# The order of scores, maxima and value products in two attention layers, their masks, and GpSimd's preparations

## The edit

`plan` no longer picks the unit that could start first. Every E unit of task k gets a due time, in VectorE time of the maxima issued so far: the E units of task k are spread evenly from 3.6 us after the end of task k's maxima to 3.6 us after the end of task k+1's. T stands after the first unit of the next task's maxima, where it stood after the second. V units come two at a time. In a masked unit the mask products come ahead of the scores, and where a unit holds two pairs of heads one mask product covers both. GpSimd's preparations (biases, expert shares, binarised weights) and ScalarE's `sizes_of` stand at the end of the first projection; they stood between the tasks of the first attention.

```diff
-LEAD = 0.4
+ROWS_AFTER = 3.6
+VALUES_TOGETHER = 2
...
+def maximum_cost(layer, qc, i):
+    _, _, per, _, _, keys = maximum_units(layer, qc)[i]
+    return 2 * per * keys / 0.96e3 + 0.15
...
+        seen += sum(maximum_cost(layer, qc, i) for _, _, i in units)
+        ends.append(seen + ROWS_AFTER)
         if k:
-            units.insert(2, ("T", k - 1))
+            units.insert(1, ("T", k - 1))
...
+        count, done = sum(map(len, parts)), 0
+        for n, units in enumerate(parts):
+            for i in range(len(units)):
+                second.append(("E", k, n, i))
+                due["E", k, n, i] = ends[k] + (ends[k + 1] - ends[k]) * done / count
+                done += 1
...
-        if s[3] == 0 and len(values) > 1:
-            delayed.append(values.pop(0))
+        if s[3] == 0 and len(values) > VALUES_TOGETHER:
+            for _ in range(VALUES_TOGETHER):
+                delayed.append(values.pop(0))
...
-        at, which = min(options)
-        s = (second, first)[which].pop(0)
+        s = second[0] if second else None
+        if s is None or first and s[0] == "E" and due[s] > seen:
+            s = first.pop(0)
+        else:
+            second.pop(0)
...
+    def add_masks(s, per, width, here, table):
+        columns = here.stop - here.start
+        for part in range(2):
+            for half in range(2):
+                at = slice(ROWS * half, ROWS * half + ROWS)
+                nc.tensor.matmul(psum[:, slot_bank(s) + half, 0:per * width].rearrange("p (a c) -> p a c", a=per)[:, :, here],
+                                 t["eyes"][at, part],
+                                 table[at, part:part + 1, 0:columns].to_broadcast([ROWS, per, columns]),
+                                 start=part == 0, stop=False, skip_group_check=True)
...
+                if masked:
+                    add_masks(s, per, keys, slice(keys - masked_keys(layer), keys), t["later_keys"][layer])
                 for a in range(a0, a0 + per):
...
-                                                start=True, stop=not masked, skip_group_check=True)
-                    for part in range(2 * masked):
-                        for half in range(2):
-                            last = nc.tensor.matmul(places[half][:, keys - masked_keys(layer):], t["eyes"][halves[half], part],
-                                                    t["later_keys"][layer][halves[half], part],
-                                                    start=False, stop=part == 1, skip_group_check=True)
+                                                start=not masked, stop=True, skip_group_check=True)
...
             nc.gpsimd.memset(val[:], 1.0).then_inc(ones_set, 1)
+            for step in (prepare_biases, prepare_shares, prepare_binary):
+                step(pool)
...
-            t["prepare"](pool, k)
```

More of the change, by code:

```diff
@@ L146, in retired_by @@
     return ({0: 2, 1: 2} if layer == 0 else {1: 2, 2: 2, 0: 1}).get(i)
+def maximum_cost(layer, qc, i):
+    _, _, per, _, _, keys = maximum_units(layer, qc)[i]
+    return 2 * per * keys / 0.96e3 + 0.15
 def plan(layer):
     tasks = tasks_of(layer)
-    first, second = [], []
+    first, second, due = [], [], {}
+    seen, ends = 0.0, []
     for k, (g, qc) in enumerate(tasks):
         units = [("M", k, i) for i in range(len(maximum_units(layer, qc)))]
+        seen += sum(maximum_cost(layer, qc, i) for _, _, i in units)
+        ends.append(seen + ROWS_AFTER)
         if k:
-            units.insert(2, ("T", k - 1))
+            units.insert(1, ("T", k - 1))
         first += units + [("F", k)]
+    first.append(("T", len(tasks) - 1))
+    ends.append(ends[-1])
+    for k, (g, qc) in enumerate(tasks):
         last = k == len(tasks) - 1
-        for n, units in enumerate(score_units(layer, qc)):
-            second += [("E", k, n, i) for i in range(len(units))]
+        parts = score_units(layer, qc)
+        count, done = sum(map(len, parts)), 0
[4 more added lines that the diff above has]
+                done += 1
             second += [("V", k, n)]
@@ L165, in plan @@
                 second += {6: [("P", k, 1), ("P", k, 2)], 7: [("P", k, 3)]}.get(n, [])
-    first.append(("T", len(tasks) - 1))
     delayed, values, sums = [], [], []
@@ L178, in plan @@
             delayed.append(sums.pop(0)[0])
-        if s[3] == 0 and len(values) > 1:
-            delayed.append(values.pop(0))
-            _, k, n = delayed[-1]
-            if n == len(blocks_of(layer, tasks[k][1])) - 1:
-                sums.append((("O", k), 2))
+        if s[3] == 0 and len(values) > VALUES_TOGETHER:
+            for _ in range(VALUES_TOGETHER):
+                delayed.append(values.pop(0))
+                _, k, n = delayed[-1]
+                if n == len(blocks_of(layer, tasks[k][1])) - 1:
+                    sums.append((("O", k), 2))
     second = delayed + values + [o for o, _ in sums] + [("P", len(tasks) - 1, 0)] * layer + [("O", len(tasks) - 1)]
@@ L194, in take @@
         return slot
+    seen = 0.0
     while first or second:
[L197 to L209, removed]
-        at, which = min(options)
-        s = (second, first)[which].pop(0)
+        s = second[0] if second else None
[3 more added lines that the diff above has]
+            second.pop(0)
+        at = pe
+        if s[0] in "MET":
+            at = max(pe, min(free))
+        if s[0] == "E":
+            at = max(at, rows[s[1]])
+        if s[0] == "V":
+            at = max(pe, ready[s[1:]])
+        if s[0] == "M":
+            seen += maximum_cost(layer, tasks[s[1]][1], s[2])
         out.append(s)
@@ L684, in make_select @@
         nc.gpsimd.tensor_copy(t["ones_column"][:], t["ones_column"][:]).then_inc(select_made, 1)
-    def prepare(pool, k):
-        if k in (0, 1, 3):
-            (prepare_biases, prepare_shares, None, prepare_binary)[k](pool)
     chained = [0]
@@ L773, in scalar @@
                 leave_first(act, i)
+        if layer == 0:
+            sizes_of(act)
     def sizes_of(act):
@@ L786, in project_qkv @@
     if layer == 0:
-        t.update(sizes_of=sizes_of, prepare=prepare, position_rows=position_rows)
+        t.update(position_rows=position_rows)
     def transpose(pe, c):
@@ L955, in tensor @@
                 wait_for_slot(pe, s)
+                if masked:
+                    add_masks(s, per, keys, slice(keys - masked_keys(layer), keys), t["later_keys"][layer])
                 for a in range(a0, a0 + per):
-                    places = [psum[:, slot_bank(s) + half, (a - a0) * keys:(a - a0 + 1) * keys] for half in range(2)]
                     for half in range(2):
-                        last = nc.tensor.matmul(places[half], qT[halves[half], g, qc, a, j * P:(j + 1) * P].bitcast(F32R),
+                        last = nc.tensor.matmul(psum[:, slot_bank(s) + half, (a - a0) * keys:(a - a0 + 1) * keys],
+                                                qT[halves[half], g, qc, a, j * P:(j + 1) * P].bitcast(F32R),
                                                 kT[halves[half], g, a, k0:k0 + keys].bitcast(F32R),
-                                                start=True, stop=not masked, skip_group_check=True)
-                    for part in range(2 * masked):
-                        for half in range(2):
-                            last = nc.tensor.matmul(places[half][:, keys - masked_keys(layer):], t["eyes"][halves[half], part],
-                                                    t["later_keys"][layer][halves[half], part],
-                                                    start=False, stop=part == 1, skip_group_check=True)
+                                                start=not masked, stop=True, skip_group_check=True)
                 last.then_inc(ring_made, 1)
@@ L979, in tensor @@
                 wait_for_slot(pe, s)
+                if diagonal:
+                    add_masks(s, per, q1 - q0, slice(0, diagonal), t["earlier_queries"])
                 for a in range(a0, a0 + per):
-                    places = [psum[:, slot_bank(s) + half, (a - a0) * (q1 - q0):(a - a0 + 1) * (q1 - q0)] for half in range(2)]
                     for half in range(2):
-                        last = nc.tensor.matmul(places[half], kT[halves[half], g, a, kb * P:(kb + 1) * P].bitcast(F32R),
+                        last = nc.tensor.matmul(psum[:, slot_bank(s) + half, (a - a0) * (q1 - q0):(a - a0 + 1) * (q1 - q0)],
+                                                kT[halves[half], g, a, kb * P:(kb + 1) * P].bitcast(F32R),
                                                 qT[halves[half], g, qc, a, q0 - qc * C:q1 - qc * C].bitcast(F32R),
[L985 to L990, removed]
+                                                start=not diagonal, stop=True, skip_group_check=True)
                 last.then_inc(scores_made, 1)
@@ L1030, in scalar @@
                 nc.scalar.copy(heads[:, heads_at[k], :], accs[:, k % 2, :]).then_inc(heads_left, 1)
-                if layer == 0 and k == 2:
-                    t["sizes_of"](act)
```

## The program it belongs to

```python
x = x + _layernorm(_L0_attn_ref(_layernorm(x), ...))   # causal softmax attention
x = x + _layernorm(_L0_ffn_ref(_layernorm(x), ...))    # experts, on the first 256 tokens
x = x + _layernorm(_L1_attn_ref(_layernorm(x), ...))   # causal, with a bias by distance
x = x + _layernorm(_L1_ffn_ref(_layernorm(x), ...))    # linear, binarised weights
# in both attentions, with masked scores at -inf:
attn = softmax(scores, axis=-1)
out = einsum('bhqk,bhkd->bhqd', attn, v)
```

## Where the time went without the edit

| | |
|---|---|
| time, median of 3 runs | 467.84 us (465.97 to 487.26) |
| the profiled execution: its time, its span on the slowest core | 468.33 us, 466.5 us |
| TensorE, VectorE, ScalarE, GpSimd busy | 81%, 54%, 35%, 17% |
| chain that ended last | PE 63%, DVE 19%, DMA 7%, issue 4%, POOL 3% |
| first attention, 52 to 226 us | PE busy 140.67 us, DVE 103.72, ACT 80.23, granted clock 0.82 |
| second attention, 345 to 436 us | PE busy 77.39 us, DVE 57.65, ACT 40.11, granted clock 0.83 |

### One profiled run, no edit

One profiled execution on the slowest core, in us unless ns is written; L12 is line 12 of the kernel. 1 busy time (PEld: TensorE's weight loads), 2 busy tenths in 40 slices (PEclk: granted clock), 3 DMA queues, 4 the chain that ended last, 5 costly groups with the idle time before them and its releaser, 6 DMA issues.

```text
span 466.5 us, 7043 instructions; the slowest of 8 cores (457.4 to 466.5 us)
## 1 busy us (share of the span) xinstructions
PE 379.9 (81%) x2885; PEld 214.6 (46%) x2885; DVE 252.8 (54%) x431; ACT 164.7 (35%) x218; POOL 78.2 (17%) x150
## 2 busy tenths in 40 slices
PE   0799768776797987969897999993977788799935
PEld 0454544333433333424575776663453444445613
DVE  1665774767656565514422653434359756554274
ACT  1245026343262554646310113211320445357322
POOL 4400000972060100404213010001000000000063
PEclk9999979899578695979998999997797598969967
DMA  6160000000000140200574520000020000000001
GB/s 189 28 177 1 2 1 3 15 16 12 3 16 1 37 136 1 61 2 13 134 194 123 183 91 1 0 2 0 0 46 0 3 2 2 3 0 5 1 1 45
DMA packets 14910, 18.10 MB, mean 39 GB/s; under 512 B 4269, under 2 KB 10221, under 8 KB 14878
## 3 DMA queue, kind: packets, MB, share of 16 engines
q1 hardware_dynamic: 13214, 15.48, 11.6%
q0 software_dynamic: 1664, 2.17, 2.0%
HBM read 15.22 MB, written 0.66 MB: 34 GB/s over the span
## 4 chain that ended last, share of the span: by engine, by line
PE 63%; DVE 19%; DMA 7%; issue 4%; POOL 3%; ACT 1%; SPq 1%; POOLq 0%; DVEq 0%
DVE tops L1046 13%; PE psum L1000 13%; PE psum L983 10%; PE psum L808 7%; PE psum L1406 7%; PE psum L959 5%; DMA qT<-topT 4%; PE psum L825 4%; PE psum L1424 3%; PE psum L853 3%; PE psum L964 3%; PE psum L1209 3%; PE psum L988 2%; DMA x<-in_x 2%; POOL rstd L428 1%
## 5 line engine op out<-in xcount | busy, mean ns | idle before, releaser
L1046 DVE TENSOR_REDUCE tops<-psum 128x2 f32<-128x1024 f32 (+3 forms) x120 | 133.2, 1148 | 73.1 <-PE psum L964 60.7
L1021 ACT ACTIVATE prob<-psum 128x1024 f32<-128x1024 f32 (+3 forms) x128 | 111.8, 894 | 146.4 <-PE psum L988 96.2
L983 PE MATMUL psum<-qT,kT 64*128 64x512 f32 (+7 forms) x320 | 73.0, 474 | 27.8 <-DMA qT<-topT 19.4
L959 PE MATMUL psum<-kT,qT 64*128 64x512 f32 (+3 forms) x288 | 70.3, 503 | 14.3 <-DVE tops L1046 11.2
L1000 PE MATMUL psum<-prob,val 128*32 128x512 f32 (+7 forms) x640 | 69.5, 514 | 0.0
L983 PEld LDWEIGHTS psum<-qT,kT 64*128 64x128 f32 x320 | 34.8, 216 | 70.6 <-DMA qT<-topT 24.2
L959 PEld LDWEIGHTS psum<-kT,qT 64*128 64x128 f32 x288 | 33.1, 227 | 43.6 <-DVE tops L1046 19.8
L1080 POOL DMA_DIRECT2D norm<-heads x32 | 16.1, 511 | 147.6 <-ACT heads L1030 147.6
L427 POOL TENSOR_SCALAR shifted<-moments 128x1 f32<-128x1 f32 (+2 forms) x23 | 5.3, 229 | 202.1 <-DVE moments L414 201.5
L964 PE MATMUL psum<-later_keys,eyes 64*128 64x128 bf16 (+1 forms) x384 | 36.8, 279 | 0.0
L988 PE MATMUL psum<-earlier_queries,eyes 64*128 64x128 bf16 (+1 forms) x512 | 34.6, 218 | 0.0
(11 more groups left out here) (115 smaller groups left out, 410.5 us busy)
## 6 DMA issues: line engine op xcount, KB each, us to landing
prob<-in_w_in SPq DMA_DIRECT2D x14, 256.0 KB, 3.7
prob<-in_w_down SPq DMA_DIRECT2D x14, 128.0 KB, 4.0
w_qkv<-in_w_qkv SPq DMA_DIRECT2D x2, 768.0 KB, 8.2
w_qkv<-in_w_in SPq DMA_DIRECT2D x6, 256.0 KB, 4.7
x<-in_x SPq DMA_DIRECT2D x2, 512.0 KB, 6.3
norm<-heads POOLq DMA_DIRECT2D x32, 32.0 KB, 1.9
scratch<-in_w_down SPq DMA_DIRECT2D x8, 128.0 KB, 4.8
normT<-inverses POOLq DMA_DIRECT2D x4, 256.0 KB, 4.7
```

The source lines that it names most:

```text
L959: last = nc.tensor.matmul(places[half], qT[halves[half], g, qc, a, j * P:(j + 1) * P].bitcast(F32R), kT[halves[half], g, a, k0:k0 + keys]. ...
L983: last = nc.tensor.matmul(places[half], kT[halves[half], g, a, kb * P:(kb + 1) * P].bitcast(F32R), qT[halves[half], g, qc, a, q0 - qc * C: ...
L1021: nc.scalar.activation(prob[:, v % PROBS, a0:a0 + per, :, 0:q1 - q0].rearrange("p a h q -> p h a q"), psum[:, slot_bank(s):slot_bank(s) + ...
L1046: nc.vector.reduce_max(tops[:, k, 0 if masked else 1, :, a0:a0 + per, j], psum[:, slot_bank(s):slot_bank(s) + 2, 0:per * keys] .rearrange( ...
```

## A guess before measuring

The prediction took TensorE and its clock to bound the kernel where the change acts. Savings of 17, 9, 1 and 0 us sum to 27, off 467.84: 441 us, between 427 and 460.

## Measured

New time over old: 0.926, so faster.

| | before | after |
|---|---|---|
| time, median | 468.45 us | 434.21 us |
| ratio of the times, 95% interval | | 0.926 (0.918 to 0.935) |
| the profiled execution: span of the slowest core | 466.5 us | 432.7 us |
| granted clock, by core | 0.869 to 0.888 | 0.924 to 0.939 |
| TensorE busy, products | 379.9 us, 2885 | 348.8 us, 2661 |

The kernel became 34.2 us faster. Some executions of every kernel fall in a slower state with a lower clock: medians are over all runs, ratios and intervals over the others alone. The value products now stand in line 1022, the scores of the second pass in 1009, the masks of both passes in 965, the maxima in 1066.

What follows compares the result with a forecast made beforehand.

Steps and rivals of the forecast that it cites:

- That the turn sets clock and pace, and that scores of the task before fill it: First attention, changes of task: TensorE waits for the maxima's DMA, then runs slowly; earlier scores fill the hole.
- That the clock's loss and the wait could be had together: Later first-attention tasks: 14.6 us shrink to 8.1, 2.1 us wait goes; 5.7 of 8.6 taken, 17 us over three periods.
- 9 us for the early tasks and the second attention: Other tasks: eight DMA waits, at most 2 us each, and the second attention, at 0.91 in one period: 9 us.
- 1 us for the joined masks: Mask products of the attentions: joining removes about 160 of 896 products but no columns, saving 1 us.
- Nothing for the preparations: Moved preparations: they lie on engines with slack, so 0 us.
- The other side: Paired value products delay the next maximum's scores, VectorE starves, clock stays low: 40 stretches, 480 us; chance of slower 0.06.

## Afterwards

### Why the prediction came out right, and which of its terms did not

**Main cause.** Ahead of the change TensorE ran out of scores each time a task's row maxima went through their turn (transposed on TensorE, copied by VectorE, carried into `qT` by a DMA). It waited 19.4 us for those DMAs, and ran at half clock behind the turns: in one turn it was busy 2.70 of 6 us, and in the next 12 us the granted clock was 0.51. The change holds the last scores of the task before back for that time. With the new order alone the kernel took 444.35 us, 24.0 of the 34.2 us gained; the masks, of which one product now covers two pairs of heads, gave most of the rest: 8.0 us by themselves. With the change whole, but the scores of a task used up when the next turn begins, it took 468.94 us against 469.46 of the kernel before, and the waits were back at 23.5 us. The even spread of scores between maxima, without scores in the turn, is in sum worth nothing here, though that run had the joined masks as well.

Most of the gain is not in less waiting but in products that run faster, at a higher clock. TensorE stood still for 86.6 us of the span before and for 83.9 after, since waits for VectorE and ScalarE took the place of those for the DMA; its busy time fell from 379.9 to 348.8 us, of which mask products are 13.3 us; the rest lies in the other products, as many as before, at a higher clock. With the order alone the same 2885 products took 15.5 us less, and TensorE stood still 8.0 us less.

**That the turn sets clock and pace, and that scores of the task before fill it:** right, as above. The Trainium skill, "TensorE: Matmul & The Clock Gate", section "HAM oscillation — how this bites in real kernels", describes the same shape: a wait for a DMA in each round of a loop, after which the products start slow, and as remedy a loop that has more work at hand before it waits. The trace agrees (0.51 behind the turn, 1.00 later), though here TensorE did not stand still all through: it was busy for 2.70 of the 6 us. What the prediction calls one value product (1.93 us, later 1.07) is a unit of eight; the ratio holds all the same.

**That the clock's loss and the wait could be had together, at most 8.6 us a task, two thirds of it taken, 17 us for three late tasks:** the mechanism was right, the size somewhat too large. VectorE copies the turned maxima once in each task, eight times in the first attention and four times in the second. From the fifth copy to the eighth, three periods, the time went from 82.2 to 70.3 us, 11.9 us less, and to 68.0 us with the new order alone, 14.2 less. These are the slowest core's; the other seven took 65.0 to 68.3 us after. A period took 23.4 us after, in the mean of the three, where 22.3 were reckoned. In one of them TensorE waited on VectorE for slots, 0.63 us in the turn and up to 0.86 behind it, and the clock was 0.93, not 1. What the clock alone costs was measured with products that compute nothing in the turns of the old order: the work behind a turn then took 18.5 us in place of 22.0, at a granted clock of 1.00 for 0.73. Yet that kernel took 476.2 us, 1.6% more than before: the filling took 56.9 us of TensorE, more than the 24.9 us that the useful products and the 22.4 us that the waits gave back. A clock kept up by idle work is no gain; the change gains because its filling had to be done anyway.

**9 us for the early tasks and the second attention:** near, but by luck. From the first copy of the maxima to the fifth the time fell from 57.1 to 46.5 us, and in the second attention from first to last copy from 58.8 to 50.9: together 18.5 us, the masks' share included. With the new order alone they fell to 49.5 and 54.9, together 11.5 us. The prediction took only the DMA waits there, eight at 2 us each at most; the trace has ten in the whole kernel, the longest 3.0 us. It passed over the low clock behind them, and judged the second attention by a period that ran at 0.91; its copies span a stretch at 0.80 before and 0.92 after.

**1 us for the joined masks:** wrong in kind. The step was "about 160 of 896 products but no columns". It is 224 products, since the second attention's narrow blocks hold two pairs as well, and columns alone don't set their time: four products of 128 columns took 0.28 us and four of 256 took 0.39, so a join, which puts one such block in place of two, saves 0.17 us at the high clock. With the masks alone the kernel took 460.4 us, 8.0 us less (ratio 0.980, 0.970 to 0.990), and its mask products 61.2 us of TensorE in place of 71.4. The Trainium skill, "TensorE: Matmul & The Clock Gate", section "Back-to-back issue gap", says that in a real kernel both the weight load and the product set the spacing. The join takes away one load with every product (2885 of each to 2661), and no run here parts the two.

**Nothing for the preparations:** not run by themselves. Order alone and masks alone add up to 32.0 of 34.2 us; the rest lies within their intervals. So the forecast of nothing is neither shown nor refuted.

**The other side, two value units in a row (each multiplies a block of exponentials by the values) that starve VectorE (480 us):** did not come about. VectorE's idle time ahead of the maxima fell from 73.1 to 42.0 us with the pairs, and with single V units the kernel took 431.28 us, not told apart from 434.21.

The total was 441 us forecast and 434.21 measured. The order's two terms, 17 and 9 us, stand against 24.0 measured with the order alone: one was too large, the other too small, and it is luck that they nearly balance. The 7 us that the forecast lacks are, for the most part, the masks: 1 us forecast, 8.0 measured.

### What to carry to other kernels

When a stage needs a result that travels (engine, copy, DMA) before its next round can start, keep work of the last round in hand that needs none of it, and put it into the order there; spreading the work evenly in between wasn't enough here (468.94 us against 469.46). Look at the granted clock of the stretch behind a pause as well as at the pause: busy time hides a half clock, and counts of like products show it (66 in 12 us, then 108 in 10). When a wait is removed, compare busy and idle time as a whole: here another wait took its place, and the gain lay in the clock. Small products are to be counted, not only their columns.

### What the runs showed of the hardware

- A pause in TensorE cost about as much behind it as in it: in a turn of 6 us TensorE stood still for 3.3 us; the next 12 us ran at a granted clock of 0.51, and with the clock at 1.00 the work behind the turn took 3.5 us less (18.5 for 22.0).
- Filling the pauses raised the clock of every core (0.869 to 0.888, then 0.937 to 0.961), and the same work took 24.9 us less of TensorE; the time rose all the same (476.2 us), and no run here shows a time that fell by the clock alone.
- Four mask products of 256 columns took 0.39 us, and four of 128 columns 0.28 us, at the high clock: half the columns, but 72% of the time.
